# Adding the normalised rows on GpSimd, and taking the diagonal from the counts earlier, in a four-layer graph network

**Trace summary.** One profiled execution on the slowest core, in us unless ns is written; L12 is line 12 of the kernel. 1 busy time (PEld: TensorE's weight loads), 2 busy tenths in 40 slices (PEclk: granted clock), 3 DMA queues, 4 the chain that ended last, 5 costly groups with the idle time before them and its releaser, 6 DMA issues.

```text
span 861.7 us, 13555 instructions
## 1 busy us (share of the span) xinstructions
PE 792.2 (92%) x3933; PEld 618.9 (72%) x3934; DVE 528.1 (61%) x943; ACT 321.1 (37%) x542; POOL 139.2 (16%) x186
## 2 busy tenths in 40 slices
PE   3899899999999989997999969988989999999983
PEld 1556788888888876676888857877867777777761
DVE  7787832421441487887023675897487878778751
ACT  1563512521431204533211253332255555556531
POOL 2000000000000210000000500212134343545321
PEclk9999899999999998998999998987999999999997
DMA  7500000000000010000101103002998949874632
GB/s 173 162 1 2 1 1 1 1 0 1 1 1 1 31 52 0 1 1 1 49 1 45 72 2 120 1 0 90 335 339 271 312 94 361 268 201 73 155 60 35
DMA packets 32292, 71.39 MB, mean 83 GB/s; under 512 B 4387, under 2 KB 4637, under 8 KB 32243
## 3 DMA queue, kind: packets, MB, share of 16 engines
q1 hardware_dynamic: 24480, 53.31, 17.8%
q0 software_dynamic: 6272, 14.68, 8.5%
q10 hardware_dynamic: 1491, 2.73, 0.9%
HBM read 96.53 MB, written 12.72 MB: 127 GB/s over the span
## 4 chain that ended last, share of the span: by engine, by line
PE 77%; DVE 15%; issue 4%; ACT 2%; DMA 1%; DVEq 1%; ACTq 0%; POOL 0%; POOLq 0%
PE PS L1125 22%; PE PS L1159 10%; PE PS L1378 9%; PE PS L1425 8%; PE PS L1257 5%; PE PS L1067 4%; PE PS L1372 4%; PE PS L1200 3%; PE PS L1410 3%; PE PS L1049 2%; PE PS L1356 1%; PE PS L1387 1%; PE PS L1098 1%; DVE XN L1495 1%; PE PS L1302 1%
## 5 line engine op out<-in xcount | busy, mean ns | idle before, releaser
L1125 PE MATMUL PS<-CTR,YH 125*128 125x500 f32 (+1 forms) x480 | 164.4, 358 | 2.3 <-DVE YL L1683 2.3
L1125 PE MATMUL PS<-CTR,YL 125*128 125x500 f32 (+1 forms) x480 | 163.8, 356 | 0.0
L1125 PEld LDWEIGHTS PS<-CTR,YH 125*128 125x128 f32 x480 | 91.6, 191 | 15.6 <-DVE YL L1683 2.6
L1125 PEld LDWEIGHTS PS<-CTR,YL 125*128 125x128 f32 x480 | 91.8, 191 | 13.0
L2006 DVE TENSOR_TENSOR W1L<-WB,W1H 128x1152 fp32r<-128x1152 f32 x56 | 74.0, 1356 | 17.1 <-issue 10.1
L1425 PE MATMUL PS<-WB,YF 128*128 x168 | 78.6, 605 | 2.5 <-issue 1.7
L1710 DVE TENSOR_TENSOR ZL<-PS,ZH 128x500 fp32r<-128x500 f32 (+1 forms) x36 | 21.1, 591 | 90.4 <-ACT ZH L789 90.4
L1378 PE MATMUL PS<-W1H,XGH 128*128 128x384 f32 x168 | 73.2, 436 | 0.0
L976 ACT CAST W1H<-WB 128x1152 fp32r x56 | 64.2, 1151 | 16.3 <-issue 11.0
L1378 PE MATMUL PS<-W1L,XGH 128*128 128x384 f32 x168 | 57.3, 341 | 0.0
L1378 PE MATMUL PS<-W1H,XGL 128*128 128x384 f32 x168 | 56.9, 339 | 0.0
(11 more groups left out here) (393 smaller groups left out, 1638.9 us busy)
## 6 DMA issues: line engine op xcount, KB each, us to landing
WB<-in_w SPq DMA_DIRECT2D x28, 1536.0 KB
WB<-in_w SPq DMA_DIRECT2D x28, 768.0 KB
WB<-in_b SPq DMA_DIRECT2D x28, 384.0 KB
X<-in_x SPq DMA_DIRECT2D x1, 2240.0 KB
xn_dram<-XN SPq DMA_DIRECT2D x1, 2240.0 KB
WNEXT<-in_W SPq DMA_DIRECT2D x2, 1024.0 KB, 10.1
SR<-in_sw SPq DMA_DIRECT2D x1, 1536.0 KB, 7.7
out<-X ACTq DMA_DIRECT2D x1, 1120.0 KB
```

The source lines that it names most:

```text
L1125: mm = nc.tensor.matmul(dest, lhs, rhs, start=(t == 0 and h == 0), stop=(t == NT - 1 and h == 1))
```

**Timings so far.**

| what | value |
|---|---|
| median of three runs | 865.25 us (862.41 to 865.94) |
| profiled execution, its time and its span | 863.68 us, 861.7 us |
| mean granted TensorE clock | 0.967 |
| busy: PE, DVE, ACT, POOL | 792.2 (92%), 528.1 (61%), 321.1 (37%), 139.2 us (16%) |
| chain that ended last: PE, DVE, issue | 77%, 15%, 4% of the span |
| last normalisation of the second graph block ends | 383.5 us |
| last low part YL ends, first four banks are full | 395.9 us, 399.8 us |
| last add of XN to X ends, next product starts | 403.9 us, 404.8 us |
| aggregation of the second graph block starts | 423.8 us |

**Computes.**

```python
x = x + gnn0(layernorm(x))      # 3 layers: relu(segment_sum((x @ W)[src] * norm)), loops added once more
x = x + ffn0(layernorm(x))      # two nets of 3 small layers on 5 features of a row; adds to 33 columns
x = x + gnn1(layernorm(x))
x = x + ffn1(layernorm(x))      # shared and 16 routed experts, top 2

def gnn1(x):                    # x is here the normalised input, xn
    mean_agg = segment_sum(x[src], dst) / max(count, 1)
    h = mean_agg @ W_l.T + b_l + x @ W_r.T
    h = (h - mean(h, 0)) * rsqrt(var(h, 0) + EPS) * gamma + beta
    return relu(h) + x          # so the residual becomes x + xn + relu(...)
```

**Modification.** Ten adds of XN to X go from VectorE to GpSimd, which waits until all ten normalisations are done. The subtraction of the diagonal moves on VectorE from behind the low parts into the third of the five rounds of the first FFN. Before it reads X again, after the column statistics of the second graph block, VectorE waits for the ten adds.

```diff
--- before.py
+++ after.py
@@ -593,6 +593,10 @@
                                ).then_inc(ffn_weights, 1)
             pool.tensor_tensor(w2l[0:GU + 1], w2f, f32(w2h[0:GU + 1]), ALU.subtract).then_inc(ffn_weights, 1)
 
+            for t in range(NT):
+                pool.wait_ge(xn_ready, NT)
+                pool.tensor_tensor(X[0:NP, t, :], X[0:NP, t, :], XN[0:NP, t, :], ALU.add).then_inc(xn_added, 1)
+
             pool.wait_ge(mean_ready, FT * len(SPLITS))
             pool.memset(b2r[0:KC, :], 0.0).then_inc(b2_clear, 1)
             pool.memset(cw[:, :, :], 0.0).then_inc(cw_clear, 1)
@@ -1806,6 +1810,8 @@
                 for t in (2 * c, 2 * c + 1):
                     v.bn_stats(stats[0:NP, t, 0, :], X[0:NP, t, 0:OUT0])
                     v.bn_stats(stats[0:NP, t, 1, :], X[0:NP, t, OUT1:D])
+                if c == 2:
+                    self_loops(ALU.subtract, loops_ready)
                 if c == 3:
                     split_weight(3, WRAW[:, :, :])
             dve.wait_ge(y3_turned, NRC)
@@ -1852,9 +1858,6 @@
                                 ).then_inc(sxt_ready, 1)
             for t in range(NT):
                 low_part(LAYERS * NT + t, t, XN[0:NP, t, :])
-            self_loops(ALU.subtract, loops_ready)
-            for t in range(NT):
-                v.tensor_tensor(X[0:NP, t, :], X[0:NP, t, :], XN[0:NP, t, :], ALU.add).then_inc(xn_added, 1)
 
             for n in range(len(SF) + 1):
                 if n < len(SF):
@@ -1900,6 +1903,7 @@
                     link(v.bn_aggr(hmv[:, f, :], hst[:, f, :, :].rearrange("p s k -> p (s k)")))
                     v.tensor_scalar(hs[:, 0, f:f + 1], hmv[:, f, 1:2], EPS, None, ALU.add).then_inc(hstat, 1)
             scale_shift(FT - 1)
+            dve.wait_ge(xn_added, NT)
             for t in range(NT):
                 dve.wait_ge(back_ready, t + 1)
                 v.tensor_tensor(X[0:NP, t, :], PS[0:NP, 2 + t % 2, :], X[0:NP, t, :], ALU.add).then_inc(back_read, 1)
```

**Estimate beforehand.** The prediction took TensorE's wait for ScalarE to empty a bank into HT, behind the adds, as the bound. From 865.25 us it took 7.3 (4.99 idle, 2.35 slow restart) and added 0.3: 858.2 us, range 855.0 to 861.2.

**Outcome.** The kernel needs nearly the same time, 0.35% less.

The kernel after takes 860.04 us (median of 12 runs, 857.29 to 862.38) against 863.75 us before (median of 12, 861.66 to 865.94). The ratio is 0.9965, with a 95% interval from 0.9951 to 0.998: faster, by 1.7 to 4.2 us, where 7.0 us had been forecast. The profiled execution took 862.06 us, 2.0 us above that median, with a span of 860.3 us and a mean granted clock of 0.965. Executions of one kernel differ by 4 to 5 us, so the traces are compared stage by stage and not by their whole spans.

A forecast was written before the change was run, and what follows sets the result against it.

The forecast's parts named there:

- What bounds the kernel there: At 396 to 410 us: TensorE, four banks full, waits 4.99 us for ScalarE's HT, held by the tenth add of XN.
- What there is to gain: At HT's hand-over: 4.99 us of TensorE idle time plus 2.35 us of slow restart, 7.3 us, all on the chain.
- The diagonal in the FFN: VectorE's 2.08 us subtraction moved into the FFN, where VectorE has 1.50 us idle: counted as 0 to 0.5 us.
- The step that failed: VectorE's ZL and YL beside GpSimd's adds: may run a little slower, 0.3 us for both together.
- near 396.5: Start of HT after the change, once the last low part (395.8) or GpSimd's adds (394.5 to 396.5) are done.
- So its idle time goes, and with it the slow restart: TensorE's four banks last until about 399.8, past HT's start, so 4.99 us idle and 2.35 us slow restart go.
- GpSimd's own time: Ten adds on GpSimd from 383.5, after the last normalisation: 11 to 13 us, done at 394.5 to 396.5.
- The rival: GpSimd's adds hardly reach memory until 395.8, end at 408.3, time 869.7 us; slower by over 0.5% given 0.02.

**Why the prediction was right about the direction and wrong in one term.**

The kernel became 0.35% faster (ratio 0.9965, 0.9951 to 0.998; 860.04 us after, 863.75 before). The forecast was 858.2 us in a range of 855.0 to 861.2: the direction held, but about half of the expected 7.0 us came. That 860.04 lies in the range is partly luck. The sum started from 865.25 us, the median of three runs; from the median of twelve, 863.75, the same gain gives 856.7 us and a range up to 859.7.

- **What bounds the kernel there: right.** TensorE had filled its four PSUM banks and waited for ScalarE to empty them into HT, which has XN's storage and may be written only when XN has been read for the last time. HT started 20.44 us after the last normalisation before the change and 17.96 us after it, and TensorE's idle time fell by as much, from 4.99 to 2.49 us.
- **What there is to gain: right.** The sum of 4.99 us of idle time and 2.35 us of slow restart was 7.3 us. With five adds on GpSimd, all of them beside ZL (the low parts of the turned rows, made first), and five on VectorE behind YL (the low parts of XN), the idle time was gone, the next products took 16.74 us instead of 18.98, and the stage from the last normalisation to the aggregation was 7.2 us shorter (33.02 instead of 40.25 us); the kernel took 857.71 us, a ratio of 0.9922 (0.9894 to 0.995).
- **The diagonal in the FFN: right.** 0 to 0.5 us had been named for it, and the sum took nothing. From the FFN's writing of FTT to the last normalisation it takes 55.15 us with the diagonal in it and 55.14 without.
- **The step that failed: "ZL and YL may run a little slower beside GpSimd; I take 0.3 us for both together".** No row stood behind the 0.3 us. ZL lost nothing (6.12 us against 6.11), but the ten low parts YL took 11.69 us instead of 6.11, that is 5.6 us more. GpSimd's adds read X and XN in SBUF, the low parts XN and YH in SBUF, and the two engines take turns, one instruction each: a low part lasts 1.79 us instead of 0.69, an add 1.74 us instead of 1.28. Five of the ten adds fell into the low parts. Counted from the last normalisation, the low parts therefore ended at 17.93 us and not at 12.4, HT started behind them at 17.96 where the forecast's "near 396.5" stands for 13.0, and the four banks were full at 16.3. This is the main cause of the measured outcome: with the five adds beside the low parts taken away, these took 6.11 us again and the rest of the gain came.
- **"So its idle time goes, and with it the slow restart": wrong for that reason.** 2.49 us of idle time remained, and TensorE restarted at a granted clock of 0.50, which lasted from 401.1 to 404.2 us; before the change it was 0.50 from 404.9 to 409.4. The stretch behind got 0.71 us shorter instead of the 2.35 that had been counted.
- **GpSimd's own time: too short.** 11 to 13 us were expected, 14.30 measured, since four adds also waited for their turn. It was not what HT waited for.
- **The rival had the right kind of cause and the wrong course.** It had GpSimd shut out until VectorE was done and priced that at 869.7 us. In fact neither engine is shut out for good.

The trace before already held the price of the failed step. The shared expert's GpSimd rows, from which the forecast took 1.08 to 1.26 us for an add, have VectorE rows beside them:

```profile
576.40 0.73 DVE L1942 SCALAR_TENSOR_TENSOR ST<-SG,SC,ST 128x500 f32<-128x500 f32 x1
...
581.91 1.07 POOL L643 TENSOR_TENSOR TL<-ST,TH 128x500 fp32r<-128x500 f32 x1 [2.04 <-ACT TH L915]
582.23 1.29 DVE L1942 SCALAR_TENSOR_TENSOR ST<-SG,SC,ST 128x500 f32<-128x500 f32 x1
```

VectorE's operation, with SG and ST in SBUF, takes 0.73 us by itself; begun while GpSimd works, it takes 1.29 us and ends 0.54 us after GpSimd does. In the kernel after, the first low part ends 0.54 us after the add that began beside it.

The Trainium skill, page "SBUF — State Buffer", section "Who interferes with whom", says that a VectorE instruction with two SBUF inputs contends with a GpSimd instruction that reads SBUF, that the port pair which the two share is an exclusive lock, and that a VectorE instruction with at most one SBUF input, outside the 2-port perf modes, does not contend. The traces agree: low parts of 1.79 us with the adds beside them against 0.69 without, and ZL, whose first input is in PSUM, at 6.12 us with the adds and 6.11 without. That the place of the inputs makes the difference rests, in the runs, on this contrast of ZL and YL; no run moved an input of one and the same operation.

The two halves of the change do not add up. In the trace the diagonal alone shortened the stage by 2.7 us and the adds alone by 3.2 us, and together they gave 3.2. With the adds on GpSimd the wait for HT no longer passes through the diagonal. The adds alone gave the time of the whole change (861.29 us, ratio 0.9967, 0.9951 to 0.9983). The diagonal alone, with its stage 2.7 us shorter, was not measurably faster (862.68 us, ratio 0.9992, 0.9972 to 1.0013). The intervals of the two halves overlap, so their times do not settle which is worth more, and why the time of the second did not follow its stage stays open.

**What to carry to other kernels.**

Before work goes from VectorE to GpSimd, look at what VectorE does at the same moment and count the inputs in SBUF on both sides: beside a VectorE operation that reads PSUM the move was free here, beside one that reads two SBUF tensors a pair took 1.7 us, most of the sum of both alone (0.69 and 1.28). Here it paid to give GpSimd only the five adds that fit beside the first kind and to leave the rest on VectorE. Where a trace shows the two engines side by side, read the rows of both, as the one that loses the time need not be the one that is moved. When one wait hangs on two engines, ask for each half of a change which of them ends last when the other half is made; here moving the diagonal shortened the stage by 2.7 us by itself and by nothing more beside the adds.

**What the runs showed of the hardware that was not expected.**

The turns are one for one: while both engines had work, adds started at 389.84, 391.55, 393.27 and 394.97 us and low parts at 390.36, 392.07, 393.78 and 395.48, and neither engine ran two in a row. A turn of both took 1.7 us, about 0.26 us less than the 0.69 us of a low part and the 1.28 us of an add beside ZL, so a small part of the two does overlap. An add on GpSimd of X to itself took 1.04 us, of X and XN 1.28 us, at the same 512 elements a partition; no run shows why. The turns do not need a tile in common: X added to itself stretched a low part of XN and YH to 1.52 us.
